# New slots, opening and end for a Mamba-style block with LoRA, and LoRA tables summed on GpSimd

## The chip, the cores and the metric

The kernel runs on the 8 cores of one Trainium2 chip, the same program on each. A core computes 128 of the 1024 tokens (2 sequences of 512): core 4b + c has chunk c of sequence b. The metric is the device time in microseconds of the slowest core.

## The reference

An attention-free mixer is followed by a layer norm, a dense layer with LoRA and a second layer norm. All data are float32. Cut to what matters:

```python
h = x * rsqrt(mean(x * x) + EPS) * norm_w
proj = h @ in_proj_w.T                       # gate 8192, hidden 8192, B 1024, C 1024, dt 128
hBC = silu(causal_conv(hBC, conv_w, conv_b)) # 4 taps over the tokens
dt = softplus(dt + dt_bias); A = -exp(A_log)
M = (C . B) * exp(segsum(A * dt))            # per head, inside a chunk of 128 tokens
y = M @ (hid * dt) + (C . state) * exp(A_cs) + Dp * hid
yg = y * silu(gate)
y = group_rmsnorm(yg) * gnorm_w              # 8 groups of 1024 channels
x = layernorm(x + x + y @ out_proj_w.T)
A_eff = gate_n @ lora_A; B_eff = gate_n @ lora_B      # 16 tables of rank 32
x = layernorm(x + x @ kernel + bias + B_eff(A_eff x) + lora_B_shared(lora_A_shared x))
```

## The kernel before

**Tiles.** A core holds its own 128 tokens and the (up to) 384 before them, zeros where there are none. The 128 heads form 8 groups of 16; a group `g` has ten tiles of 128 channels, `t` = 0 (B), 1 (C, own tokens only) and 2 to 9 (hidden). Tile `n = 10 g + t` is one *slot* of the program. The four compute engines and the SP queue each have a stream of their own, written out by hand as a loop over slots, and meet only in semaphores.

**A tile.** SP loads its weights (`load_tile`), ScalarE casts them to a rounded high part (`split_tile`), GpSimd takes the rest as a low part (`tile_lo`). TensorE multiplies in three products for each of four slices, high by high, high by low, low by high (`project`, lines 364 to 366), into one of two PSUM banks. ScalarE applies the last tap (`conv_last`, line 635), VectorE the three others (`conv_rest`, line 793), ScalarE silu (`conv_silu`, line 648). `project(n)` waits until `conv_rest(n - 2)` has freed its bank. A hidden tile is then turned by TensorE two slots later (`turn_hidden`, line 421), scaled by VectorE (`take_hidden`, `hin`, line 808), and three slots after its projection multiplied for the earlier chunks (`form_past`, line 448).

**A half group.** After four hidden tiles TensorE forms the own-chunk products (`form_own`, line 461, in slots 8 and 2) with the decay matrices `dec`, which come by a broadcast load from DRAM, a subtraction on GpSimd (on VectorE for group 0, `difference`), magnitude and exponential on ScalarE (lines 666 and 670, for the next group in slots 7 and 8) and the product with `cbm` on VectorE (`times_cross`). VectorE adds the parts and applies the gate (lines 836 to 856), ScalarE casts the high part of the gated output (`y_hi`, line 684) and squares it (`squares`, line 675), VectorE makes the low part (`y_lo`, line 863) and sums squares (`reduce_squares`). In the kernel before `y_hi`, `squares` and `y_lo` of a group's first half stand in slot 0 of the next group, those of the second half in slots 4 and 5. Output weights come in pairs of tiles: `load_out` on SP, `split_out` on ScalarE (line 621), `out_lo` on GpSimd (line 1062), `project_out` on TensorE in slots 3, 5, 7, 9 of the next group. Each group's output is scaled by its norm factor and added to `acc` by VectorE (`add_out`, line 894).

**Opening.** After two projections (dt and B) VectorE computes softplus by a polynomial of nine steps (line 926), with taps of tiles in between, then the cumulative sums (`s_cs`), and ScalarE the decays; `turn_decays` and `turn_inputs` on TensorE bring them into `tmq`, which `take_hidden` needs.

**LoRA.** A selector `lsel` of four slices (the core's gate values spread over a repeated identity, line 1104) is multiplied with the four slices of `lora_a` and `lora_b` (`lora_factor`, line 500, after the projections of slots 6 and 7), ScalarE copies each result (line 738), and four products (`lora_product`, line 509, slots 9 to 12) are added into `weff` by VectorE (`take_product`). The tables are loaded in slots 2 and 3 of SP's stream, behind the write of the decays.

**End.** TensorE forms the last group's products and its four output pairs. After the last `add_out` VectorE takes mean and variance, subtracts the mean, TensorE (kept busy by four products with zeros, line 592) transposes the result, ScalarE copies it, and four products with `weff` (line 602) follow; then bias, a second norm and the store.

The order of each engine's work around the change is the order of the calls in these slot loops; nothing is planned at run time.

## Time and profile before

| | us |
|---|---|
| median of 3 runs (511.16 to 512.38) | 511.16 |
| the profiled execution | 511.37 |
| its span on the slowest core (core 5) | 509.5 |
| TensorE busy in the span | 464.2 (91%) |
| VectorE busy | 344.7 (68%) |
| ScalarE busy | 273.6 (54%) |
| GpSimd busy | 272.4 (53%) |
| mean granted TensorE clock, cores 0 to 7 | 0.952 to 0.962 of full |

The profile is of one execution. PE is TensorE, DVE VectorE, ACT ScalarE, POOL GpSimd, SP the queue that issues loads. A timeline row has the start from the span's beginning, the time it takes, the engine, the line, the operation with the tiles it writes and reads, and how many are merged (xN); a bracket gives the idle time of the engine before it and what ended that. A matmul on float32 data is recorded as two instructions.

### The profile page before, as it was taken

To read this page: it belongs to the slowest core of one execution; us is meant where nothing else is said; L and a number is where in the kernel's file an instruction comes from. 1 tells how busy PE (TensorE), PEld (TensorE's weight loads), DVE (VectorE), ACT (ScalarE), POOL (GpSimd) and SP (SyncE) were. 2 spreads that over 40 slices of the span, in tenths; PEclk is the share of its full clock that TensorE was granted. 3 is DMA by queue.
4 is the path that set the end of the run, shared out by engine and by line. 5 is a ranking of instruction groups with operands and counts; after the bars stand their busy time and mean duration, and the time that the engine had idled before them with its cause. 6 is when DMAs were issued, how large, how long until landed. Compare 5 with 4: busy or idle time off the path is not lost.

```text
span 509.5 us, 7693 instructions; the slowest of 8 cores (504.2 to 509.5 us)
## 1 busy us (share of the span) xinstructions
PE 464.2 (91%) x2711; PEld 385.7 (76%) x2711; DVE 344.7 (68%) x538; ACT 273.6 (54%) x445; POOL 272.4 (53%) x234
## 2 busy tenths in 40 slices
PE   7847799799989999899989998999989998999674
PEld 3636667578878888788878887888878887888541
DVE  2493666678495877686686849586767767786543
ACT  4525544754764558365746486456737483643410
POOL 5503434367535882578355854587247825654701
PEclk9797999999998999899989999999989998999879
DMA  7409981177324954497517832474328532551000
GB/s 221 142 12 239 278 337 44 56 214 226 125 85 119 253 124 124 118 217 204 125 46 227 224 131 78 158 219 138 126 104 219 196 125 61 156 185 54 1 22 21
DMA packets 39093, 73.27 MB, mean 144 GB/s; under 512 B 4144, under 2 KB 12736, under 8 KB 38672
## 3 DMA queue, kind: packets, MB, share of 16 engines
q1 hardware_dynamic: 38640, 72.18, 49.0%
q10 hardware_dynamic: 288, 0.52, 0.4%
q8 instruction: 22, 0.36, 0.3%
q0 software_dynamic: 128, 0.09, 0.2%
q14 instruction: 15, 0.12, 0.1%
HBM read 72.38 MB, written 0.39 MB: 143 GB/s over the span
## 4 chain that ended last, share of the span: by engine, by line
PE 52%; DVE 26%; ACT 12%; issue 7%; DMA 1%; POOL 1%; DVEq 0%; POOLq 0%; ACTq 0%
DVE conv L793 14%; PE bank L364 10%; PE bank L365 10%; PE bank L366 10%; PE bank L434 8%; PE bank L448 4%; ACT conv L635 3%; DVE ygl L863 3%; DVE hin L808 3%; PE bank L461 3%; ACT dec L670 3%; ACT dec L666 3%; PE bank L421 2%; PE bank L412 2%; PE bank L500 1%
## 5 line engine op out<-in xcount | busy, mean ns | idle before, releaser
L793 DVE SCALAR_TENSOR_TENSOR conv<-bank,ctab,conv 128x511 f32<-128x511 f32 (+3 forms) x240 | 169.9, 708 | 125.1 <-ACT conv L635 119.3
L1056 POOL TENSOR_TENSOR wcl<-rawc,wch 128x512 fp32r<-128x512 f32 x77 | 99.0, 1287 | 92.7 <-ACT wch L615 92.7
L364 PE MATMUL bank<-hTh,wch 128*128 128x512 f32 x292 | 123.8, 424 | 3.6 <-DVE conv L793 1.9
L365 PE MATMUL bank<-hTl,wch 128*128 128x512 f32 x292 | 116.9, 401 | 0.0
L366 PE MATMUL bank<-hTh,wcl 128*128 128x512 f32 x292 | 116.5, 399 | 0.0
L1070 POOL TENSOR_SCALAR dT<-conv,ctab 128x128 f32<-128x128 f32 x64 | 61.1, 955 | 87.1 <-ACT conv L648 87.1
L635 ACT ACTIVATE conv<-bank,ctab 128x512 f32<-128x512 f32 x80 | 59.4, 743 | 82.0 <-PE bank L366 81.8
L648 ACT ACTIVATE conv<-conv 128x512 f32<-128x512 f32 x64 | 40.5, 632 | 87.6 <-DVE conv L793 87.6
L1062 POOL TENSOR_TENSOR wol<-rawo,woh 128x1024 fp32r<-128x1024 f32 x30 | 71.2, 2374 | 24.9 <-ACT woh L621 24.9
L434 PE MATMUL bank<-hTo,wgt 128*128 128x128 f32 x512 | 73.3, 290 | 0.0
L434 PEld LDWEIGHTS bank<-hTo,wgt 128*128 128x128 f32 x512 | 66.2, 203 | 3.6 <-issue 3.5
L364 PEld LDWEIGHTS bank<-hTh,wch 128*128 128x128 f32 x292 | 56.5, 194 | 14.4 <-DVE conv L793 2.1
L366 PEld LDWEIGHTS bank<-hTh,wcl 128*128 128x128 f32 x292 | 56.0, 192 | 13.7
L448 PE MATMUL bank<-cbT,hin 128*128 128x128 f32 x384 | 54.7, 279 | 12.7 <-DVE hin L808 12.7
L365 PEld LDWEIGHTS bank<-hTl,wch 128*128 128x128 f32 x292 | 56.3, 193 | 10.2
L448 PEld LDWEIGHTS bank<-cbT,hin 128*128 128x128 f32 x384 | 48.1, 192 | 14.1 <-DVE hin L808 13.4
L615 ACT CAST wch<-rawc 128x512 fp32r<-128x512 f32 x77 | 46.8, 609 | 0.7 <-DMA rawc<-w_tiles 0.7
L808 DVE TENSOR_TENSOR hin<-bank,tmq 128x512 f32<-128x512 f32 x64 | 43.5, 681 | 3.6 <-PE bank L421 3.6
L421 PEld LDWEIGHTS bank<-id_sb,conv 128*128 128x128 f32 x256 | 31.9, 141 | 12.0 <-issue 4.2
L421 PE MATMUL bank<-id_sb,conv 128*128 128x128 f32 x256 | 38.7, 274 | 1.0 <-DVE cbm L816 1.0
L621 ACT CAST woh<-rawo 128x1024 fp32r<-128x1024 f32 x30 | 31.1, 1038 | 0.0
L1078 POOL TENSOR_TENSOR dec<-dec,tmq 128x512 f32<-128x512 f32 x28 | 29.3, 1059 | 0.0
(112 smaller groups left out, 523.5 us busy)
## 6 DMA issues: line engine op xcount, KB each, us to landing
rawc<-w_tiles SPq DMA_DIRECT2D x73, 256.0 KB, 4.4
wgt<-w_gate SPq DMA_DIRECT2D x64, 256.0 KB, 3.3
rawo<-w_out SPq DMA_DIRECT2D x30, 512.0 KB, 4.7
dec<-cs_scr SPq DMA_DIRECT2D x16, 512.0 KB, 6.5
ecsb<-ecs_scr SPq DMA_DIRECT2D x16, 256.0 KB, 6.8
wcc<-w_c SPq DMA_DIRECT2D x8, 256.0 KB, 7.5
lab<-lora_a SPq DMA_DIRECT2D x1, 1024.0 KB, 11.0
lab<-lora_b SPq DMA_DIRECT2D x1, 1024.0 KB, 14.3
```

The lines of the kernel that those rows point to most:

```text
L364: nc.tensor.matmul(out_, wh, xh, start=first, stop=False)
L365: nc.tensor.matmul(out_, wh, xl, start=False, stop=False)
L366: return nc.tensor.matmul(out_, wl, xh, start=False, stop=last)
L421: ins = nc.tensor.transpose(o[:, c * P:(c + 1) * P], conv[:, n % NCV, c * P:(c + 1) * P], id_sb[:, :])
L434: ins = nc.tensor.matmul(gbank[:, q * P:(q + 1) * P], wgt[:, k % NGW, kd, :], hTo[:, kd, HIST:], start=(kd == 0), stop=(kd == KD - 1))
L448: ins = nc.tensor.matmul(past[:, q * P:(q + 1) * P], src[:, c * P:(c + 1) * P], cbT[:, c * P:(c + 1) * P], start=(c == 0), stop=(c == PRE ...
L635: nc.scalar.activation(conv[:, n % NCV, 0:n_out], bank[(n + 1) % 2][:, skip:skip + n_out], ACT.Identity, scale=tab(g, w + TAPS - 1), bias= ...
L793: V.scalar_tensor_tensor(out=o, in0=i, scalar=tab(g, w + TAPS - 1 - s), in1=o, op0=ALU.mult, op1=ALU.add).then_inc(done, 1)
L808: V.tensor_tensor(hin[:, k % NIN, :].rearrange("p (c h n) -> p c h n", c=NC, h=2), bank[2 + i % 2][:, :].rearrange("p (c h n) -> p c h n", ...
L1056: G.tensor_tensor(wcl[:, i % NW].rearrange("p k n -> p (k n)"), rawc[:, i % NRAW, :], wch[:, i % NW].rearrange("p k n -> p (k n)").bitcast ...
L1062: G.tensor_tensor(wol[:, q % 2, :], rawo[:, q % 2, :], woh[:, q % 2, :].bitcast(F32), ALU.subtract).then_inc(wo_lo, 1)
L1070: G.tensor_scalar(dT[:, k % CT, :], conv[:, n % NCV, OWN:], tab(k // CT, CD + k % CT), None, ALU.mult).then_inc(skp, 1)
```

## The change

`y_hi`, `squares` and `y_lo` of a first half move into slot 9 of their own group (ScalarE and VectorE), those of the second half into slots 3 and 4, and each of the four tiles signals by itself. The group's additions and gate follow directly in slots 8 and 2. The fourth output pair moves from slot 9 of the next group to slot 1 of the one after (its cast and difference to slot 9), except for the last two groups. The opening, slots 0 to 5 of group 0, is written out anew on every engine. At the end, the last squares are summed on TensorE without VectorE's reduction; the transposes take `acc` before the mean is subtracted, and the mean comes back through the column sums of `weff` (a product with a matrix of ones, `sum_columns`); the zero products go. The LoRA tables are loaded before the write of the decays; GpSimd multiplies their four slices by the gates (`scale_factor`, two instructions of 1024 columns a table) and adds them to one (`add_factor`), and one product with a plain selector takes the place of four. The diff, cut to its core:

```diff
-        pe_, pp, prelu, pdt = (gy[:, i * SEQ:(i + 1) * SEQ] for i in range(4))
+        pe_ = sq[:, 0:SEQ]
+        pp, prelu, pdt = (gy[:, i * SEQ:(i + 1) * SEQ] for i in range(1, 4))
...
# SP
+                if g == 1:
+                    sp.wait_ge(dm0, h + 1)
...
             load_tile(6)
+            sp.dma_start(la, lora_a).then_inc(s_la, 16)
+            load_tile(7)
+            sp.dma_start(lb, lora_b).then_inc(s_lb, 16)
...
+            for k in range(CT // 2, CT - 1):
+                load_gate(k)
             sp.wait_ge(s_cs, NC)
...
-                    if t in (6, 8):
-                        load_out(g * NPAIR + (t - 6) // 2)
+                    if t == 6:
+                        load_out(g * NPAIR)
+                    if t == 0 and g > 0:
+                        load_out((g - 1) * NPAIR + 1)
...
 # TensorE
+            def sum_last(where):
+                pe.wait_ge(red, 2 * NG - 1)
+                pe.wait_ge(sqd, 2 * NG)
+                parts = [sqs[:, LAST % 2 * 2, :]] + [sq[:, HALF + q * P:HALF + (q + 1) * P] for q in range(CT // 2)]
+                for i, part in enumerate(parts):
+                    ins = nc.tensor.matmul(where, part, onec[:, :], start=(i == 0), stop=(i == len(parts) - 1))
+                ins.then_inc(nrm, 1)
+            def sum_columns():
+                pe.wait_ge(hev, NHID)
+                for k in range(KD):
+                    ins = nc.tensor.matmul(bank[2][:, :], onesm[:, :], weff[:, k, :],
+                                           start=(k == 0), stop=(k == KD - 1))
             def lora_factor(i):
-                for k in range(KD):
-                    ins = nc.tensor.matmul(bank[7][:, :], lsel[:, k, :], (la, lb)[i][:, k, :],
-                                           start=(k == 0), stop=(k == KD - 1))
+                pe.wait_ge(s_ladd, 2 * (i + 1))
+                nc.tensor.matmul(bank[7][:, :], lsel, (la, lb)[i][:, 0, :], start=True, stop=True
+                                 ).then_inc(s_ab, 1)
...
             project(0)
+            project(1)
+            for k in range(CT // 2):
+                gate_tile(k)
+            project(2)
+            cross(0)
+            project(3)
+            project(4)
+            project(5)
+            turn_decays()
+            turn_inputs()
+            turn_hidden(0)
+            gate_tile(4)
+            turn_hidden(1)
+            gate_tile(5)
...
-                    if g > 0 and t in (3, 5, 7, 9):
+                    if g > 0 and t in (3, 5, 7):
                         project_out((g - 1) * NPAIR + (t - 3) // 2)
+                    if g > 1 and t == 1:
+                        project_out((g - 1) * NPAIR - 1)
...
+            form_own(2 * LAST + 1, 0, CT // 2 - 1)
+            form_past(NHID - 1)
+            form_own(2 * LAST + 1, CT // 2 - 1, CT // 2)
             pe.wait_ge(sgd, 2 * NG)
             sum_squares(LAST - 1, gbank[:, 0:1]).then_inc(nrm, 1)
+            sum_columns()
             project_out(LAST * NPAIR + 1)
             project_out(LAST * NPAIR + 2)
+            project_out(LAST * NPAIR + 3, (0,))
             pe.wait_ge(nev, LAST)
+            sum_last(gbank[:, 0:1])
+            project_out(LAST * NPAIR + 3, (1,))
-            for _ in range(4):
-                zero_product(bank[2])
-            pe.wait_ge(s_x1, 1)
+            pe.wait_ge(accs, NG)
...
 # ScalarE
             conv_last(1)
+            split_tile(4)
+            conv_silu(0)
+            conv_silu(1)
+            gate_silu(0)
             conv_last(2)
+            split_tile(5)
+            take_cross(0)
+            conv_last(3)
+            conv_silu(2)
+            split_tile(6)
+            conv_last(4)
             act.wait_ge(s_cs, NC)
...
-                    if g > 0 and t in (0, 4):
-                        y_hi(2 * (g - 1) + t // 4)
-                        squares(2 * (g - 1) + t // 4)
+                    if t == 9:
+                        y_hi(2 * g)
+                        squares(2 * g)
+                    if g > 0 and t == 3:
+                        y_hi(2 * g - 1)
+                        squares(2 * g - 1)
...
+                    if g > 0 and t == (7 if g == LAST else 9):
+                        split_out(g * NPAIR - 1)
...
 # VectorE
-                if steps == 4:
+                if steps == 3:
                     dve.wait_ge(s_const, N_CONST * 16)
                     conv_rest(0)
-                if steps == 7:
                     conv_rest(1)
+                if steps == 8:
+                    conv_rest(2)
...
-            conv_rest(2)
+            conv_rest(3)
             dve.wait_ge(s_dec, PRE)
             V.tensor_tensor(pdtd, pdec, pdt[:, 0:OWN], ALU.mult).then_inc(s_dtd, 1)
+            mask_cross(0)
+            conv_rest(4)
...
+            take_hidden(0)
+            take_hidden(1)
+            conv_rest(5)
+            difference(0)
+            difference(1)
 ...
                     if t == 8:
                         take_own(2 * g)
                         take_past(2 * g)
-                    if t == 9:
                         add_parts(2 * g)
                         apply_gate(2 * g)
...
+                    if t == 9:
+                        y_lo(2 * g)
+                    if g > 0 and t == 4:
+                        y_lo(2 * g - 1)
...
+            V.scalar_tensor_tensor(out=acc[:, :], in0=colsum, scalar=nmr[:, 0:1], in1=acc[:, :],
+                                   op0=ALU.mult, op1=ALU.add).then_inc(s_r2, 1)
...
 # GpSimd
+            def scale_factor(i, h):
+                pool.wait_ge((s_la, s_lb)[i], 16)
+                o = (la, lb)[i][:, 2 * h:2 * h + 2, :]
+                G.tensor_tensor(o, o, lg[:, 2 * h:2 * h + 2].unsqueeze(2).to_broadcast([P, 2, D]), ALU.mult
+                                ).then_inc(s_lmul, 1)
+            def add_factor(i):
+                t = (la, lb)[i]
+                pool.wait_ge(s_lmul, 2 * (i + 1))
+                G.tensor_tensor(t[:, 0:2, :], t[:, 0:2, :], t[:, 2:4, :], ALU.add).then_inc(s_ladd, 1)
+                pool.wait_ge(s_ladd, 2 * i + 1)
+                G.tensor_tensor(t[:, 0, :], t[:, 0, :], t[:, 1, :], ALU.add).then_inc(s_ladd, 1)
...
+                    if n in (2, 3):
+                        scale_factor(0, n - 2)
+                    if n == 4:
+                        add_factor(0)
+                    if n in (5, 6):
+                        scale_factor(1, n - 5)
+                    if n == 6:
+                        add_factor(1)
```

## Rows read from the trace of the kernel before

**Rows 1.** TensorE timeline, cross products of groups 0, 1 and 7: start, us, operation.

```profile
39.94 2.08 PE L412 MATMUL bank<-cT,bT 128*128 128x128 f32 x8 [7.05 <-ACT cT L648]
...
104.09 1.16 PE L412 MATMUL bank<-cT,bT 128*128 128x128 f32 x8
...
433.19 1.05 PE L412 MATMUL bank<-cT,bT 128*128 128x128 f32 x8
```

**Rows 2.** TensorE timeline: slot 8 of group 3, then slot 2 of group 4.

```profile
242.33 1.10 PE L461 MATMUL bank<-dec,hin 128*64 128x128 f32 x16
...
244.27 0.48 PE L364 MATMUL bank<-hTh,wch 128*128 128x512 f32 x1
...
261.42 0.94 PE L448 MATMUL bank<-cbT,hin 128*128 128x128 f32 x6 [1.64 <-DVE hin L808]
...
262.28 1.73 PE L461 MATMUL bank<-dec,hin 128*64 128x128 f32 x16
...
265.67 0.62 PE L364 MATMUL bank<-hTh,wch 128*128 128x512 f32 x1
```

**Rows 3.** Busy time by stretch: us, busy us per engine, granted clock, DMA share, GB/s.

```profile
15.00:104.00 89.00, 73.11 (x381) 56.20 (x381) 56.81 (x93) 45.93 (x72) 31.07 (x28) 0.93 0.52 155
...
20.00:40.00 20.00, 11.04 (x68) 9.45 (x66) 16.20 (x29) 8.46 (x16) 1.52 (x2) 0.93 0.12 30
...
263.50:264.00 0.50, 0.50 (x7) 0.17 (x3) 0.42 (x2) 0.09 (x1) 0.50 (x1) 0.50 0.00 0
```

**Rows 4.** TensorE timeline: tiles 7, 9 and the next group's first, group 3.

```profile
239.74 0.40 PE L364 MATMUL bank<-woh,ygh 128*128 128x512 f32 x1
...
251.96 0.39 PE L364 MATMUL bank<-woh,ygh 128*128 128x512 f32 x1
...
253.35 0.60 PE L421 MATMUL bank<-id_sb,conv 128*128 128x128 f32 x4
...
257.26 0.60 PE L421 MATMUL bank<-id_sb,conv 128*128 128x128 f32 x4
```

**Rows 5.** ScalarE timeline, slots 8 and 9 of group 3.

```profile
245.47 1.28 ACT L670 ACT_TABLE_LOAD   x1
...
248.68 0.76 ACT L635 ACTIVATE conv<-bank,ctab 128x512 f32<-128x512 f32 x1
...
253.80 1.28 ACT L684 ACTIVATE ygh<-gy,ctab 128x128 fp32r<-128x128 f32 x4 [0.19 <-DVE gy L856]
...
254.98 0.61 ACT L675 ACTIVATE sq<-gy 128x512 f32<-128x512 f32 x1
```

**Rows 6.** Groups by line, whole span: busy us, mean ns, idle before.

```profile
L793 DVE SCALAR_TENSOR_TENSOR conv<-bank,ctab,conv 128x511 f32<-128x511 f32 (+3 forms) x240 | 169.9, 708 | 125.1 <-ACT conv L635 119.3
...
L1056 POOL TENSOR_TENSOR wcl<-rawc,wch 128x512 fp32r<-128x512 f32 x77 | 99.0, 1287 | 92.7 <-ACT wch L615 92.7
...
L1062 POOL TENSOR_TENSOR wol<-rawo,woh 128x1024 fp32r<-128x1024 f32 x30 | 71.2, 2374 | 24.9 <-ACT woh L621 24.9
...
L500 PE MATMUL bank<-lab,zz 128*128 128x512 f32 x16 | 7.2, 592 | 0.0
```

**Rows 7.** Line 926 (polynomial) on VectorE: duration ns min/median/max.

```profile
L926 DVE SCALAR_TENSOR_TENSOR gy<-gy x9: 681/691/1757, 22.5 to 32.4; 128x512 f32<-128x512 f32 x9
```

**Rows 8.** TensorE timeline, the end.

```profile
477.95 0.80 PE L364 MATMUL bank<-woh,ygh 128*128 128x512 f32 x1 [3.98 <-DVE ygl L863]
...
489.66 0.79 PE L364 MATMUL bank<-wch,ygh 128*128 128x512 f32 x1 [3.80 <-DVE ygl L863]
...
498.71 0.60 PE L597 MATMUL bank<-id_sb,acc 128*128 128x128 f32 x4
...
499.99 3.70 PE L602 MATMUL bank<-weff,conv 128*128 128x512 f32 x8 [0.68 <-ACT conv L778]
```

**Rows 9.** VectorE timeline, the last addition of an output.

```profile
496.25 0.75 DVE L894 SCALAR_TENSOR_TENSOR acc<-bank,rg,acc 128x512 f32<-128x512 f32 x1 [0.72 <-POOL rg L1089]
```

**Rows 10.** GpSimd timeline, low part of the last group's first output weights.

```profile
472.01 2.38 POOL L1062 TENSOR_TENSOR wol<-rawo,woh 128x1024 fp32r<-128x1024 f32 x1 [0.51 <-ACT woh L621]
```

More of the change, by code:

```diff
@@ L450, in form_past, with form_own @@
                 ins.then_inc(yd, 1)
-            def form_own(a):
-                pe.wait_ge(hev, (a + 1) * CT // 2)
+            def form_own(a, first=0, last=CT // 2):
+                pe.wait_ge(hev, a * CT // 2 + last)
                 pe.wait_ge(mm, a + 1)
                 need(pe, p1, a)
-                for q in range(CT // 2):
+                for q in range(first, last):
                     k = a * CT // 2 + q
@@ L767, in _ @@
                         split_tile(NTILES + 2)
-                    if n > 2:
-                        conv_last(n)
-            y_hi(2 * LAST)
+                    conv_last(n)
             conv_silu(NTILES - 1)
-            squares(2 * LAST)
             split_out(LAST * NPAIR + 1)
@@ L776, in _ @@
             squares(2 * LAST + 1)
+            act.wait_ge(s_col, 1)
+            nc.scalar.copy(colsum, bank[2][:, :]).then_inc(s_colc, 1)
             act.wait_ge(s_x1T, 1)
```

204 lines of the change are left out of this document (91 added, 113 removed).

## The prediction

> **What bounds the kernel now.** I read the timeline of TensorE first, at the point that comes back once in every group of heads: the cross products of B and C (line 412). They start at 104.09 us in group 1 and at 433.19 in group 7 [rows 1], so a group takes (433.19 - 104.09) / 6 = 54.85 us. Nearly all of it is TensorE work without a gap. The one gap is at the group's third tile: the product with the earlier chunks waits 1.64 us for VectorE's `hin`, and after it the clock falls. The 16 own products and the gate tile up to the next projection take 265.67 - 262.28 = 3.39 us there, against 244.27 - 242.33 = 1.94 in the slot where the clock is up [rows 2]; the granted clock in between is 0.50, the 1.2 GHz level [rows 3]. The pattern stands at the start of each of groups 2 to 7, six times. So a boundary costs 1.64 idle and about 1.6 of half clock, 3.25 in all, and a group without it would be 51.6. Outside the groups two stretches are not bound by TensorE's work. In the opening, 15 to 104 us, it is busy for 73.1 of 89 us [rows 3], and 7.05 of the rest is one wait, for C of group 0 [rows 1]. At the end it stops twice, for 3.98 and 3.80 us, both times for the low part of the gated output, and restarts at half clock [rows 8].
>
> **The new slots.** TensorE does the same work per group; the fourth output pair (projection, ScalarE's cast, GpSimd's difference, its load) moves from slot 9 to slot 1 of the next group but one in TensorE's order, and `y_hi`, `squares` and `y_lo` of a first half move from the next group into slot 9. VectorE thus no longer has 2 us of `y_lo` before tile 0's taps, and TensorE has six output products, 253.35 - 251.96 = 1.39 us [rows 4], to do in slot 1 just before the wait of rows 2. By the order of the queues `hin` of the last tile is then ready with some 0.2 us to spare, so that wait goes.
>
> What is late next is ScalarE in slot 9, since the exponentials of the next group end in slot 8. Count from the end of tile 7's projection. Tap 0.8, VectorE's three taps 3 x 0.708 plus gaps = 2.3 [rows 6], silu 0.6, magnitude 1.0, table load 1.3, two exponentials 1.9, tap of tile 8 0.8, then the moved `y_hi` 1.3 and squares 0.6, the second table load 1.3, silu of tile 8 0.6 [rows 5] (the exponentials from the load's end to the tap, the magnitude as one of them, silu as squares). Passes in a row overlap by about 0.1, and tile 8's silu ends at 12.4. Behind it stand the moved cast of output weights 1.0, the gate's silu 0.6, the tap of tile 9 0.8, three taps 2.3 and a silu 0.6: 17.5. TensorE meanwhile has, from tile 7's end, 251.96 - 239.74 = 12.2 us to tile 9's end (the third pair stays there) and 257.26 - 253.35 = 3.9 for the next tile [rows 4]: 16.1. It waits 0.2 for tile 8 and about 1.2 for tile 9, 1.4 in all. The half clock I take as gone, since the stop is shorter than the 1.64 that brought it. A boundary thus gets 3.25 - 1.4 = 1.85 us shorter, and six of them 11.1. The bounds: nothing left to wait (19.5), or the old loss with the new wait, 1.4 + 1.6 = 3.0 (1.5).
>
> The other queues have room. On SP the load of output pair 1 goes from slot 8 to slot 0, behind GpSimd's difference of pair 3, and is needed three slots later; both tile loads behind it are needed three slots later too. GpSimd's difference of pair 3, 2.37 us [rows 6], falls into slot 9, where it now waits for ScalarE. If that cover went, tile 2's low part would be late by at most those 2.37.
>
> **The opening.** Tiles 3, 4 and 5 of group 0 are projected before the decays are ready, gates 0 to 3 fill the wait for tile 0's taps, and the cross product no longer stands behind a table load and the decays: the 7.05 goes. In its place tile 5 waits for the bank of tile 3, whose taps stand behind the polynomial, two more tiles of taps and the scans: about 3.5 us by laying the queues side by side. Further waits there: 1.2 for the second LoRA factor, 0.9 for the first write of `weff`, 2.1 at the start of group 1, where there is no output pair yet. That is 7.7 idle for the 15.4 of now (89 - 73.1, less 0.5 before the first projection): 7.7 gained. ScalarE has two table loads more; they are in that sum.
>
> The LoRA part: eight TensorE products, 16 records with 7.2 us [rows 6], become two, 1.8: 5.4 gained. The price is on GpSimd: four scalings of 1024 columns, two additions of 1024 and two of 512, by 2.37 and 1.29 each about 16.8 us, less 1.1 for the smaller selector. They stand between its tile differences, where it is idle for most of the opening. The tables are loaded before the write of the decays instead of behind it, when DMA is busy 12% [rows 3], so the 2 MB cost nothing, and GpSimd finds them.
>
> GpSimd's work is not free for VectorE. Of nine polynomial steps (median 691 ns) one took 1757 [rows 7], while GpSimd ran one difference of 512 columns, 1.29 us long [rows 6]: VectorE stood for 1.07. A scaling is twice as long. One that begins just ahead of the polynomial or the softplus sum, and one just ahead of the two differences of group 0's decays, delay the chain by up to 2.37 each; none of it is the other bound. I take 2.7. The Trainium skill (SBUF — State Buffer, section "SBUF: two separate sides") says that GpSimd and those VectorE ops that read two SBUF inputs share one pair of ports as an exclusive lock, held for a whole instruction by whoever starts first; the row of 1757 ns agrees. As an estimate by that rule, three scalings that start just ahead would cost 7.1 us in full, 4.4 more than my sum has.
>
> Two new waits have something behind them. The factor product in slots 6 and 7 waits for GpSimd's sums, and the transposition of the next tile stands behind it on TensorE; by the order of the queues the second sum is ready about when ScalarE has copied the first factor, which it waits for in any case. SP's load of group 1's decays now waits for the two differences of group 0, and the first output weights and tile 12 stand behind it, needed four slots later: nothing.
>
> The new stop of 3.5 to 6 us will be followed by half clock as now, 1.8 us for 2.1 now. Opening: 7.7 + 5.4 + 0.3 - 2.7 = 10.7, rounded to 11; bounds 6 to 15.5.
>
> **The end.** With `y_lo` of the first half made in slot 9, the first stop ends with GpSimd's low part of the weights, 472.01 + 2.38 = 474.4 [rows 10], not at 477.95 [rows 8]: 3.55, and six products at full clock save 1.3 more. The second stop, 3.80 and some 2.4 of half clock for twelve products, shrinks because each tile signals by itself; but the column sums, four products as long as the 3.70 of line 602 [rows 8], are put in TensorE's way there. I take 3.4 back and 0.3 gained by summing the squares ahead of the last tile: 3.1. Last, the transposes start right behind the last addition, 496.25 + 0.75 = 497.0 [rows 9], not at 498.71: 1.7, while the statistics and one more VectorE op of 0.75 lie beside the final products' 3.70. Sum 9.6. The four zero products that held the clock up are removed; if the 1.0 and 0.7 of idle that remain lower it, the final products lose up to 3.7. So 6 to 10.
>
> **The sum.** 11 + 11.1 + 9.6 = 31.7. The profiled execution took 511.37 (span 509.5, 1.9 around it), 0.2 over the median of 511.16: 511.37 - 31.7 = 479.7.
>
> **Rivals.** (a) *The clock falls in spite of all.* For it: any stop at the boundary has so far been followed by half clock, six times in six; against it, the new one is shorter and at another tile. Price 6 x 1.6 = 9.6: 489. (b) *GpSimd is in the way.* Two or three scalings hold VectorE in the opening and both factors come late, so that TensorE's saved 5.4 turns into a wait: 5 to 6 more, 485.5. This is also the case in which the LoRA part does nothing of what it says. (c) *No new stop.* If the second table load finishes beside the moved work and the port costs nothing, the boundaries give 8.4 more and the opening 2.7: 468.6. (d) *Slower than before.* ScalarE in slot 9 now has `y_hi` ahead of silu and tap of the next tiles, and `y_hi` waits for VectorE's gate, which waits for TensorE's own products. If VectorE is late there, ScalarE holds TensorE, which holds VectorE. With opening and end kept (20.6), the kernel is slower once each boundary loses over 3.25 + 20.6 / 6 = 6.7 us, five times the 1.4 found; at 7.6 it would be 517. Against it: VectorE idles several us in slot 8.
>
> **How the numbers follow.** Forecast 0.44 (its own range 475 to 484), (a) 0.20, (b) 0.16, (c) 0.13, (d) 0.05, and 0.02 for losses that just cancel. The range, 467 to 492, reaches to (c) below and past (a) with a part of (b) above; some 0.15 is left out, for (d) and for (a) and (b) together. A measurement of this kernel tells about 0.3% from no change, 1.5 us: faster 0.93, same 0.02, slower 0.05.
>
> **What would show it.** Right: line 412 of group 1 near 93 us; 53.0 us from one to the next; a stop of 1 to 1.4 us before the turn of tile 9 and none before the earlier-chunk products of slot 2; granted clock 1.0 at the boundaries; the last addition 8 us earlier behind tile 79 than now. Wrong: half clock at each boundary, the new factor product waiting over 2 us for GpSimd, polynomial steps of 2 to 3 us, or ScalarE idle for `y_hi` in slot 9.

## The result and the profile after

The changed kernel takes 487.8 us, the median of 4 runs (487.57 to 488.0), against 511.69 in the same comparison (4 runs, 511.16 to 512.38). The ratio is 0.9532, with a 95% interval of 0.9516 to 0.9549: 23.9 us less. I had forecast 31.7 less: 487.8 is inside the range that I stated, 467 to 492, but outside the 475 to 484 of the forecast itself. The slowest core (core 1) has a span of 485.6 us against 509.5. Ratios and intervals here and below leave out the runs in which the cores of one die were disturbed; medians do not.

I read the same points as before. First the timeline of TensorE at the cross products of groups 0, 1, 2 and 7, the counterparts of [rows 1], with the two stops of the opening and the two factor products among them:

```profile
30.27 0.94 PE L423 MATMUL bank<-cT,bT 128*128 128x128 f32 x7
...
43.33 0.80 PE L375 MATMUL bank<-hTh,wch 128*128 128x512 f32 x1 [6.26 <-DVE conv L846]
...
56.81 1.02 PE L531 MATMUL bank<-lab,zz 128*128 128x512 f32 x2
...
61.31 2.07 PE L445 MATMUL bank<-hTo,wgt 128*128 128x128 f32 x8 [2.37 <-DMA wgt<-w_gate]
...
66.64 1.02 PE L531 MATMUL bank<-lab,zz 128*128 128x512 f32 x2
...
95.52 1.13 PE L423 MATMUL bank<-cT,bT 128*128 128x128 f32 x8 [0.76 <-ACT cT L686]
...
150.27 0.94 PE L423 MATMUL bank<-cT,bT 128*128 128x128 f32 x7
...
416.03 1.05 PE L423 MATMUL bank<-cT,bT 128*128 128x128 f32 x8
```

From group 2 to group 7 a group takes (416.03 - 150.27) / 5 = 53.15 us. The first one, 150.27 - 95.52 = 54.75, has hardly moved from the 54.85 of [rows 1]. The boundary of groups 3 and 4, where [rows 2] had a wait of 1.64 and half clock behind it:

```profile
242.03 0.63 PE L432 MATMUL bank<-id_sb,conv 128*128 128x128 f32 x4 [0.34 <-ACT conv L686]
...
247.15 0.63 PE L432 MATMUL bank<-id_sb,conv 128*128 128x128 f32 x4 [1.01 <-ACT conv L686]
...
251.02 0.83 PE L459 MATMUL bank<-cbT,hin 128*128 128x128 f32 x6
251.77 1.09 PE L472 MATMUL bank<-dec,hin 128*64 128x128 f32 x16
```

The turns of the last two hidden tiles wait 0.34 and 1.01 us for ScalarE's silu. The products with the earlier chunks wait for nothing, and the 16 own products take 1.09 us where they took 1.73 [rows 2]. The stretches of the page, counterparts of [rows 3] (us, busy us of TensorE, its weight loads, VectorE, ScalarE and GpSimd, granted clock, DMA share, GB/s), show the clock at its upper level through all later groups and lower in the opening than the 0.93 of before:

```profile
15.00:95.52 80.52, 70.13 (x370) 55.45 (x370) 58.81 (x90) 47.50 (x72) 45.06 (x34) 0.90 0.57 170
...
100.00:450.00 350.00, 340.98 (x2154) 291.53 (x2153) 259.07 (x400) 208.34 (x335) 207.28 (x171) 1.00 0.53 157
```

The end, the counterpart of [rows 8]: output products behind tile 79, the column sums, the sums of squares, the transposes and the final products.

```profile
457.28 0.50 PE L375 MATMUL bank<-woh,ygh 128*128 128x512 f32 x1 [0.48 <-POOL wol L1117]
...
463.38 3.68 PE L523 MATMUL bank<-weff,onesm 128*128 128x512 f32 x8
466.49 0.80 PE L375 MATMUL bank<-woh,ygh 128*128 128x512 f32 x1
...
470.49 1.03 PE L514 MATMUL bank<-onec,sq 128*128 128x1 f32 x8
...
473.24 0.66 PE L635 MATMUL bank<-id_sb,acc 128*128 128x128 f32 x4 [0.92 <-DVE acc L947]
474.57 5.20 PE L640 MATMUL bank<-weff,conv 128*128 128x512 f32 x8 [0.68 <-ACT conv L831]
```

The two stops of 3.98 and 3.80 us are gone, but the eight final records take 5.20 us, against 3.70 [rows 8]. So it is on six of the eight cores (5.09 to 6.17 us); cores 4 and 6, with the same two waits ahead, have 3.70.

Where the 23.9 us come from, slowest core against slowest core: up to the cross of group 1, 104.09 - 95.52 = 8.6; from there to the cross of group 7, 329.10 - 320.51 = 8.6; from there to the end, 76.3 - 69.6 = 6.7. The forecast had 11, 11.1 and 9.6.

The core matters in the opening. Up to the cross of group 1 the eight cores took 89.55, 89.64, 90.16, 91.56, 93.30, 94.02, 95.19 and 95.52 us; the time is that of the last. The four late ones are not late for one reason. Cores 1 and 3 begin late (first cross at 30.3, the others at 26.9 to 28.9) and wait 2.4 and 2.0 us for a gate's load, as in the row at 61.31. The other two (cores 5 and 7) have a stop of 2.2 and 1.9 us at tile 4, which has its cause in the polynomial; the section on the new LoRA part in the combination shows it.

### The profile page after: what moved, and what is told of

Read it like the earlier page. It is cut to its first block, busy times and chain, and to the rows that moved or that the text cites. A ratio compares the mean times of both kernels' runs of the same rounds, so it can differ in the third digit from the quotient of the medians.

```text
span 485.6 us, 7694 instructions; the slowest of 8 cores (478.2 to 485.6 us)
## 1 busy us (share of the span) xinstructions
PE 452.4 (93%) x2705; PEld 373.9 (77%) x2705; DVE 346.0 (71%) x540; ACT 276.8 (57%) x448; POOL 274.7 (57%) x239
## 4 chain that ended last, share of the span: by engine, by line
PE 56%; ACT 16%; DVE 16%; issue 5%; DMA 4%; SPq 1%; POOL 1%; POOLq 0%; ACTq 0%; DVEq 0%
PE bank L375 11%; PE bank L377 11%; PE bank L376 11%; DVE conv L846 10%; PE bank L445 8%; PE bank L459 5%; ACT conv L673 4%; PE bank L432 4%; DMA wgt<-w_gate 3%; ACT conv L686 2%; ACT dec L708 2%; ACT woh L659 2%; PE bank L472 2%; ACT ygh L722 1%; DVE gy L981 1%
## 5 line engine op out<-in xcount | busy, mean ns | idle before, releaser
L1125 POOL TENSOR_SCALAR dT<-conv,ctab 128x128 f32<-128x128 f32 x64 | 49.0, 765 | 98.9 <-ACT conv L686 98.4
L445 PE MATMUL bank<-hTo,wgt 128*128 128x128 f32 x512 | 69.6, 281 | 2.5 <-DMA wgt<-w_gate 2.4
L445 PEld LDWEIGHTS bank<-hTo,wgt 128*128 128x128 f32 x512 | 62.8, 194 | 5.3 <-issue 2.7
L376 PEld LDWEIGHTS bank<-hTl,wch 128*128 128x128 f32 x292 | 56.5, 193 | 10.4
L459 PE MATMUL bank<-cbT,hin 128*128 128x128 f32 x384 | 53.4, 276 | 0.6 <-DVE hin L861 0.6
L432 PEld LDWEIGHTS bank<-id_sb,conv 128*128 128x128 f32 x256 | 30.4, 140 | 23.2 <-DVE hin L861 15.3
```

What stands on the lines that cost most here:

```text
L376: nc.tensor.matmul(out_, wh, xl, start=False, stop=False)
L432: ins = nc.tensor.transpose(o[:, c * P:(c + 1) * P], conv[:, n % NCV, c * P:(c + 1) * P], id_sb[:, :])
L445: ins = nc.tensor.matmul(gbank[:, q * P:(q + 1) * P], wgt[:, k % NGW, kd, :], hTo[:, kd, HIST:], start=(kd == 0), stop=(kd == KD - 1))
L459: ins = nc.tensor.matmul(past[:, q * P:(q + 1) * P], src[:, c * P:(c + 1) * P], cbT[:, c * P:(c + 1) * P], start=(c == 0), stop=(c == PRE ...
L1125: G.tensor_scalar(dT[:, k % CT, :], conv[:, n % NCV, OWN:], tab(k // CT, CD + k % CT), None, ALU.mult).then_inc(skp, 1)
```

## The experiments

My theory at this point: the slots do what was predicted; the new end is worth little beyond them, because the clock falls before the final products; the LoRA part gives back on the port what it saves on TensorE. The rivals: the LoRA part is a real gain, or the loads hold the opening. Twelve runs tell these apart. Each is compared with the kernel before, on the same chip.

### The slots alone

The kernel before with the new slots only: opening, end and LoRA as they were.

```diff
-                    if g > 0 and t in (0, 4):
-                        y_hi(2 * (g - 1) + t // 4)
-                        squares(2 * (g - 1) + t // 4)
+                    if t == 9:
+                        y_hi(2 * g)
+                        squares(2 * g)
+                    if g > 0 and t == 3:
+                        y_hi(2 * g - 1)
+                        squares(2 * g - 1)
```

> The kernel before with the new slots alone (output pair 3 in slot 1, high and low parts of the gated output in slots 9, 3 and 4), its own opening, LoRA and end. Theory: the slots are worth what they cost TensorE at the boundaries, 54.85 to 53.15 us a group, 10 us over six, and the first stop of the end, 4.9: about 496.5 us; cross products of group 1 still near 104, a stop of 1.0 before tile 9's turn, clock up. Rival: the gain of the slots needs the new opening, or the half clock comes back: above 503.

Measured: 500.45 us, ratio 0.9798 (0.9763 to 0.9833). Two crosses on its slowest core, groups 3 and 4:

```profile
214.42 1.05 PE L416 MATMUL bank<-cT,bT 128*128 128x128 f32 x8
...
253.00 0.63 PE L425 MATMUL bank<-id_sb,conv 128*128 128x128 f32 x4 [0.33 <-ACT conv L656]
...
258.11 0.63 PE L425 MATMUL bank<-id_sb,conv 128*128 128x128 f32 x4 [1.01 <-ACT conv L656]
...
267.57 1.05 PE L416 MATMUL bank<-cT,bT 128*128 128x128 f32 x8
```

The period is 267.57 - 214.42 = 53.15, with the same two stops, so the whole change of the period belongs to the slots. From the cross of group 7 to the end it takes 69.8 us, against 69.6 with the new end. The slots alone make the end 6.5 us shorter; everything that was written for the end adds 0.2, or 1.75 once a zero product keeps the clock up (below: 68.05). The total is 4 us above the 496.5 expected, between it and the rival's 503. On this core the opening is longer than before: the product ahead of the cross of group 1 waits 3.35 us for VectorE's `weff` (before, one at 96.02 waits 1.09), and the cross stands at 105.73, 1.6 later, and takes 2.08 us, half clock. Why was not tried.

### The old LoRA products in the changed kernel

```diff
-                nc.tensor.matmul(bank[7][:, :], lsel, (la, lb)[i][:, 0, :], start=True, stop=True
-                                 ).then_inc(s_ab, 1)
+                for k in range(KD):
+                    ins = nc.tensor.matmul(bank[7][:, :], lsel[:, k, :], (la, lb)[i][:, k, :],
+                                           start=(k == 0), stop=(k == KD - 1))
+                ins.then_inc(s_ab, 1)
```

> The changed kernel with the LoRA part of before: eight factor products on TensorE, no scaling or adding on GpSimd, tables loaded early as in the change. Theory: the scans take 1.4 instead of 4.0 us and the two differences 2.4 instead of 3.5, which gives 3.7 back, and TensorE's factor products take 5.1 more: about 489 us, 1 to 2 over the changed kernel. Rival A, GpSimd costs VectorE nothing that matters: 493. Rival B, GpSimd's work costs more than TensorE saves: 485 or less.

Measured: 487.04 us, ratio 0.9531 (0.9497 to 0.9566). The changed kernel has 0.9532: in this setting the whole LoRA part is worth nothing that can be told. The scans of the opening (line, count, shortest, median and longest in ns) say what the port costs. First the changed kernel, then this one, both on core 1:

```profile
L994 DVE TENSOR_TENSOR_SCAN hin<-cbm,hin x4: 393/920/2050, 36.6 to 40.2; 128x128 f32<-128x128 f32 x4
```

```profile
L996 DVE TENSOR_TENSOR_SCAN hin<-cbm,hin x4: 392/408/1425, 35.6 to 37.6; 128x128 f32<-128x128 f32 x4
```

In the changed kernel a scaling on GpSimd begins at 36.66 us and takes 2.03, and one of the four scans takes 2.05 where one alone takes 0.39. The four together take 4.04 us, against 2.40 here, where one (1.43) still stands beside a difference of 512 columns. From the first cross to tile 5's projection, which waits for all this, six cores of the changed kernel take 13.1 to 13.4 us and two, which already wait at tile 4, about 15; with the old products every core takes 11.1 to 11.2.

### The cast of the fourth output pair later

The changed kernel with the cast of output weights that had moved into slot 9 placed behind tile 9's tap instead of ahead of it.

```diff
-                    if g > 0 and t == (7 if g == LAST else 9):
+                    if g == LAST and t == 7:
                         split_out(g * NPAIR - 1)
...
+                    if 0 < g < LAST and t == 9:
+                        split_out(g * NPAIR - 1)
```

> The changed kernel with ScalarE's cast of output pair 3 behind the last tap of tile 9 instead of ahead of it (groups 1 to 6). Theory: the 1.0 us stop before tile 9's turn hangs on ScalarE's queue, of which this cast is 1.0: it falls to about 0.1 to 0.3, the group takes 52.3 us instead of 53.15, and the whole about 482.8. Rival: another wait takes its place (GpSimd's difference of that pair now comes later, and the low part of tile 2 behind it): 487 to 488.

Measured: 481.73 us, ratio 0.9432 (0.9391 to 0.9472). The crosses of groups 2 and 7 stand at 146.65 and 407.73, a period of 52.22. The group of all turns (busy us, mean ns, idle us before by what ended it) had 9.0 us of waiting for ScalarE in the changed kernel (first line); here the second:

```profile
L432 PE MATMUL bank<-id_sb,conv 128*128 128x128 f32 x256 | 38.8, 274 | 9.8 <-ACT conv L686 9.0 <-DVE cbm L869 0.7
```

```profile
L432 PE MATMUL bank<-id_sb,conv 128*128 128x128 f32 x256 | 38.8, 274 | 3.9 <-ACT conv L686 2.7 <-DVE cbm L871 0.7
```

So the new stop is ScalarE's queue in slot 9, as predicted, and one cast of 1.04 us in it was worth about 0.9 us in each boundary.

### One zero product before the transposes

```diff
             project_out(LAST * NPAIR + 3, (1,))
+            for _ in range(1):
+                zero_product(bank[3])
```

> The changed kernel with one product of zeros on TensorE between the last output product and the transposes at the end. Theory: the final four products take 3.7 us instead of 5.2, since the clock no longer falls in them: 1.5 us less, 486.3. Rival: one product does not hold the clock, the products stay at 5.2, the time within 0.3 of 487.8.

Measured: 486.3 us, ratio 0.9504 (0.9476 to 0.9533). The end of its TensorE timeline:

```profile
472.34 1.02 PE L556 MATMUL bank<-zero 128*128 128x512 f32 x2
473.42 0.65 PE L637 MATMUL bank<-id_sb,acc 128*128 128x128 f32 x4
474.75 3.70 PE L642 MATMUL bank<-weff,conv 128*128 128x512 f32 x8 [0.68 <-ACT conv L833]
```

The wait of 0.92 is filled and the final products are back at 3.70, on all eight cores. That accounts for the 1.5 us (0.0028 of 511 by the ratios), though the two intervals overlap.

### The second scaling one step later

```diff
-                    if n in (2, 3):
-                        scale_factor(0, n - 2)
+                    if n == 2:
+                        scale_factor(0, 0)
...
+                        scale_factor(0, 1)
```

> The changed kernel with one edit: the second scaling of the first factor is issued on GpSimd one step later, behind the tile_lo that it stood ahead of, so that no scaling of 2 us stands beside the first tiles' scans. Theory, port: the four scans that took 4.04 us in the changed kernel (393 ns alone, up to 2,050 ns beside a scaling) fall to 2.4 to 2.8 us, the stop at the first projection (6.26 us) falls by 1.2 to 1.8 us, and the first cross of group 1 comes 1 to 2 us earlier in the median of the cores: about 486.3 us. Rival, the stop moves: tile 8's load and the gate's load end last in group 1's opening, so the cross stays within 0.5 us and the time is 487.8.

Measured: 487.05 and 489.67 us, too few runs for a ratio. Its slowest core:

```profile
L994 DVE TENSOR_TENSOR_SCAN hin<-cbm,hin x4: 397/398/424, 39.4 to 40.4; 128x128 f32<-128x128 f32 x4
```

The delay is gone from the scans, which fell below the range expected (1.37 us for all four; three other cores have 2.40). The time did not follow. From the first to the second cross this core takes 66.3 us, and the median of the eight is 66.0 against 63.8 in the changed kernel. On six of the eight the second factor's product now takes 1.85 to 2.05 us, half clock, in place of 1.02 to 1.10. On the other two, this core among them, it waits 2.30 and 3.96 us for GpSimd's sum, behind the scaling that was moved. And on four cores the *first* scaling, which the edit did not move, stands beside the polynomial, whose five middle steps take 5.9 to 6.2 us in place of 3.9 to 4.5 on the others. So the stop was taken out at one place, another of the same kind stayed, and a wait and the clock came in behind it: this run does not price the port.

### Tile 8's load first

```diff
+            load_tile(8)
             sp.wait_ge(s_cs, NC)
...
-                    if 2 < n < NTILES + CT // 2 - 5:
+                    if 3 < n < NTILES + CT // 2 - 5:
```

> The changed kernel with one edit: the load of tile 8 is issued on SyncE ahead of the wait for the decays, instead of behind it. In the changed kernel ScalarE waited 4.34 us for this load, and the exponentials of group 0 and the half clock behind them stood that much later. Theory, the load holds the opening: ScalarE's wait goes, the first cross of group 1 comes 1 to 3 us earlier, 485 to 486.8 us. Rival, the same DMA queues bring the decays later by as much, or the gate's load ends last: within 0.7 us of 487.8.

Measured: 486.25 us, ratio 0.9516 (0.9497 to 0.9534), an interval that overlaps the changed kernel's. ScalarE's wait of 4.34 us for this load is gone, and this is what took its place:

```profile
53.93 0.63 ACT L687 ACTIVATE conv<-conv 128x512 f32<-128x512 f32 x1 [3.98 <-DVE conv L847]
```

It waits for VectorE's taps instead. The load was not what held it. The time lies in the range that the theory gave, 485 to 486.8, but for another reason, or by the spread of the opening.

### One column of the sums

The zero product of above, and of the column sums' four products only the first; the sums over the other three slices of the weights are left out.

```diff
-                for k in range(KD):
-                    ins = nc.tensor.matmul(bank[2][:, :], onesm[:, :], weff[:, k, :],
-                                           start=(k == 0), stop=(k == KD - 1))
+                ins = nc.tensor.matmul(bank[2][:, :], onesm[:, :], weff[:, 0, :],
+                                       start=True, stop=True)
```

> The changed kernel with one zero product ahead of the final transposes, as in the run of the zero product (486.3 us), and with the first of the four column-sum products (each of 512 columns, in one bank) kept in every use: the sums over the other three slices of the weights are left out. Eight products in all at the end become two, which prices them: they took 3.68 us on TensorE. Theory, the last chain is VectorE's and the sums stand beside it: no change, 486.0 to 486.6. Rival, the last group's y waits for TensorE in the turn: up to 2.8 us less, 483.5.

Measured: 484.73 us, ratio 0.9484 (0.9468 to 0.9499). It begins the output product behind the sums 2.6 us sooner after their start (463.86 - 463.32 against 466.49 - 463.38), but then:

```profile
463.32 1.10 PE L522 MATMUL bank<-weff,onesm 128*128 128x512 f32 x2
463.86 0.79 PE L375 MATMUL bank<-woh,ygh 128*128 128x512 f32 x1
...
467.26 0.50 PE L375 MATMUL bank<-wch,ygh 128*128 128x512 f32 x1 [1.45 <-DVE ygl L917]
```

A wait of 1.45 appears for VectorE's low part. From the cross of group 7 to the end it takes 67.2 us against 68.05 with all four. So the sums stand mostly in a wait and cost about 0.9 us: more than the theory's nothing, less than the rival's 2.8. The rest of the difference in the medians lies ahead of the end, where the two kernels are the same, and is spread of the opening.

### The gains together, with the old LoRA products

Old products, late cast, zero product, tile 8 first.

```diff
+            load_tile(8)
...
-                nc.tensor.matmul(bank[7][:, :], lsel, (la, lb)[i][:, 0, :], start=True, stop=True
+                for k in range(KD):
+                    ins = nc.tensor.matmul(bank[7][:, :], lsel[:, k, :], (la, lb)[i][:, k, :],
...
+            for _ in range(1):
+                zero_product(bank[3])
...
+                    if 0 < g < LAST and t == 9:
+                        split_out(g * NPAIR - 1)
```

> The slots, opening and end of the changed kernel with the LoRA products as before, y's last cast behind the last convolution of ScalarE, one zero product ahead of the final transposes, and tile 8's load ahead of the decays. If the gains add (6.1 from the cast, 1.5 from the zero product, 0.8 from the LoRA tables, 0 to 2 from the load) the time is 477.5 to 479.5. If the second stop of the end or the opening's loads take them back, it stays at the 481.7 of the late cast alone.

Measured: 478.86 us, ratio 0.9366 (0.9350 to 0.9381). This is the lowest ratio of the study, 1.7% below the changed kernel's; two later runs cannot be told from it. The gains add: the single ratios are lower by 0.0100 (cast), 0.0028 (zero product), 0.0016 (tile 8) and 0.0001 (LoRA), 0.0145 in all, the combination's by 0.0166.

### The feed-forward weights later

```diff
-                    if n == 4:
+                    if n == 8:
                         sp.dma_start(weff[:, :, :], ffn_w).then_inc(s_kern, 16)
```

> The changed kernel with one edit: the load of the feed-forward weights (1,024 KB in one load) is issued in slot 8 of the first group and not in slot 4. In the changed kernel the DMA engines' share is 0.98 to 1.10 in every stretch from 45 to 65 us, a gate load ends a stop of 2.37 us there on the slowest core (1.35 us on the one of the run with the later scaling), and ScalarE waits 4.3 us for tile 8. Theory, the loads bound the opening of the slow cores: with a megabyte (some 3 us at 350 GB/s) out of this stretch the gate's wait goes, the half clock behind it goes too, and the first cross of group 1 comes 1.5 to 4 us earlier on the slowest core: 484 to 486.3 us. Rival, the engines' own chain (exponentials, SiLU of the LoRA's slot) bounds it: within 0.7 us of 487.8.

Measured: 489.62 us, ratio 0.9572 (0.9535 to 0.9609). The megabyte is out of the busy stretch, and with it every wait for a gate's load, yet no gain is seen. Core 6, the slowest of cores 4 to 7, waits for ScalarE's copy of the first factor, and half clock follows:

```profile
65.06 1.85 PE L531 MATMUL bank<-lab,zz 128*128 128x512 f32 x2 [1.91 <-ACT rab L792]
```

The theory that this load bounds the opening falls. The loads are at most one of several chains that end close together.

### The gains together, with the new LoRA part

The same as two sections above, but with the changed kernel's LoRA part.

```diff
-                for k in range(KD):
-                    ins = nc.tensor.matmul(bank[7][:, :], lsel[:, k, :], (la, lb)[i][:, k, :],
-                                           start=(k == 0), stop=(k == KD - 1))
+                nc.tensor.matmul(bank[7][:, :], lsel, (la, lb)[i][:, 0, :], start=True, stop=True
```

> The run of the combination (478.86 us: y's last cast behind ScalarE's last convolution, a zero product ahead of the final transposes, tile 8's load ahead of the decays), but with the changed kernel's LoRA part (scalings and adds on GpSimd, two single products) in the place of the eight products. If the LoRA part is worth nothing on the path, 478.3 to 479.5; if the locked scans cost the opening what the late scaling was to give back, 480 to 481; if the six products saved count once the rest is out of the way, 476 to 477.5.

Measured: 481.1 us, ratio 0.9412 (0.9395 to 0.9429). The intervals of the two combinations do not overlap: the LoRA part costs 0.0046 of 511, 2.3 us. The second factor's product on the slowest core of each, first with the new part, then with the old:

```profile
66.56 1.46 PE L532 MATMUL bank<-lab,zz 128*128 128x512 f32 x2 [1.89 <-ACT rab L795]
```

```profile
63.32 3.60 PE L533 MATMUL bank<-lab,zz 128*128 128x512 f32 x8
```

The old product stands without a gap at full clock. The new one waits 1.89 us for ScalarE's copy of the first factor and is partly at half clock. The stretches there (columns as above) say the same. With the new part:

```profile
62.00:66.00 4.00, 2.67 (x12) 1.82 (x10) 2.95 (x4) 3.41 (x6) 3.12 (x3) 1.00 1.10 343
66.00:70.00 4.00, 3.44 (x12) 2.48 (x12) 3.83 (x7) 2.13 (x4) 2.11 (x2) 0.65 0.80 290
```

With the old:

```profile
62.00:66.00 4.00, 4.00 (x14) 2.29 (x13) 2.86 (x5) 1.95 (x4) 1.95 (x2) 1.00 0.81 306
66.00:70.00 4.00, 4.00 (x33) 3.02 (x32) 3.26 (x3) 1.10 (x2) 2.75 (x4) 1.00 0.59 201
```

From the first to the second cross, in us, over the eight cores:

```
                      shortest   median   longest
changed kernel          62.4      63.8      65.4
old LoRA in it          63.0      64.0      64.4
combination, old        63.0      64.0      64.3
combination, new        62.6      64.8      68.4
```

With the new part the eight cores fall into two groups: cores 2, 4 and 7 take 62.6 to 63.1 us, the other five 64.6 to 68.4. What parts them stands 30 us earlier. The five middle steps of the polynomial and the first scaling on GpSimd, on core 0 (66.7 us), with tile 4's projection behind them:

```profile
27.35 6.14 DVE L986 SCALAR_TENSOR_TENSOR gy<-gy,sq 128x512 f32<-128x512 f32 x5
27.36 2.42 POOL L1145 TENSOR_TENSOR lab<-lab,lg 128x1024 f32<-128x1024 f32 x1 [1.51 <-DMA lab<-lora_a]
35.77 0.50 PE L376 MATMUL bank<-hTh,wch 128*128 128x512 f32 x1 [2.22 <-DVE conv L851]
```

And on core 2 (62.6 us), where tile 4 does not wait:

```profile
26.54 3.97 DVE L986 SCALAR_TENSOR_TENSOR gy<-gy,sq 128x512 f32<-128x512 f32 x5
25.16 1.89 POOL L1145 TENSOR_TENSOR lab<-lab,lg 128x1024 f32<-128x1024 f32 x1
```

On those five GpSimd waits 1.4 to 2.3 us for the table `lora_a`, so its scaling starts beside these steps and not ahead of them; they take 5.7 to 6.3 us, and tile 4 waits 2.1 to 2.6. On the three GpSimd waits 0.64 or less and the steps take 4.0 to 4.7. With the old part they take 3.6 on every core, and no core stops at tile 4. So the new part has two prices: this hold-up of VectorE, about 2 us (64.6 to 65.1 on the three cores whose second product still takes 1.10), and on two of its cores the clock (66.7 and 68.4, with second products of 1.46 and 2.05). No run moves the first scaling behind the polynomial, so its price is read from these cores and not from an edit.

Without either price the new part is 0.9 to 1.4 us shorter than the old part's median. The 68.4 is of a core that had begun early, the latest second cross of that run, at 96.39 us, of one with 66.7; with the old part the latest is at 94.03. The slowest of eight cores sets the time, so the spread costs more than the best core gains.

### The old combination with the weights' load later

```diff
-                    if n == 4:
+                    if n == 8:
                         sp.dma_start(weff[:, :, :], ffn_w).then_inc(s_kern, 16)
```

> The combination with the old LoRA products (478.86 us) and the feed-forward weights' load in slot 8. If the loads bound the opening, 475.5 to 477.5 us; if not, 478.3 to 479.3.

Measured: 478.92 us, ratio 0.9375 (0.9360 to 0.9390), the same as without it. No effect of the load is seen in either setting.

### The new LoRA part with both its prices mended

```diff
                 need(pe, s_abc, i)
+                for _ in range(2 if i == 0 else 0):
+                    zero_product(bank[7])
                 nc.tensor.matmul(bank[7][:, :], lsel, (la, lb)[i][:, 0, :], start=True, stop=True
...
-                    if n in (2, 3):
-                        scale_factor(0, n - 2)
+                    if n == 2:
+                        scale_factor(0, 0)
...
+                        scale_factor(0, 1)
```

> The combination with the new LoRA part (481.10 us), with the second scaling of the first factor one step later (as in the run of the later scaling) and two zero products (some 0.85 us each at full clock) ahead of the first factor's product, so that TensorE has 1.7 of the 5.2 us back that the six products less had left it. Theory, two prices: the locked scans put the first projection 1.9 to 4 us later behind the first cross (13.0 to 15.2 us against 11.2 with the old products), and the emptier stretch behind it drops the clock on some cores, where the second factor's product takes 1.5 to 2.05 us in the place of 1.02. With both mended the first projection starts 11.2 to 12 us behind the first cross, the second factor's product takes 1.02 to 1.1 us on every core, and the time is 477 to 478.9 us. Rival 1, the clock falls anyway, as in the run of the later scaling (2.04 us on most cores): 481 to 483. Rival 2, ScalarE's chain from the tables to SiLU sets the stretch whatever TensorE does: 478.9 to 480.

Measured: 480.06 us over 5 runs (478.29 to 480.27), ratio 0.9386 (0.9365 to 0.9408), between the two combinations and told apart from neither. The time that the theory gave, 477 to 478.9, missed. In the trace both mends work: the second factor's product takes 1.02 to 1.10 us on all eight cores, and on five of them the stretch from the first to the second cross is 62.6 to 62.8. On the other three it is 64.7 to 66.4. Those are the cores on which GpSimd waits longest for `lora_a` (1.45 to 2.83 us, elsewhere not at all) and the first scaling stands beside the polynomial: five steps of 6.1 to 6.3 us, tile 4 waiting (2.28 us on core 1), and half clock at that tile already. The slowest core (core 7) is one of them, so this third price, which the edit left in, is the likely reason why the time missed. The new LoRA part as tried draws level with the eight products; whether it would gain with the first scaling moved too stays open.

## Why the prediction was right and wrong

**The boundaries: right, with one of six missed.** Predicted were stops of 0.2 and 1.2 us, full clock, and 53.0 us a group; measured 0.34, 1.01, full clock and 53.15, for five of the six. The slots alone give the same period and the late cast shows that it was ScalarE's queue. The step that failed is "the pattern stands at the start of each of groups 2 to 7, six times", taken over to the gain: group 1's own length is 54.75, so 1.75 us did not come there. Its first wait is one of 0.74 us at 106.59, for VectorE's `cbm`; what makes that late was not tried and stays open. With five periods that are 0.15 too long (0.8) it makes the 2.5 us between 11.1 and 8.6.

**The opening: 8.6 for 11.** On the slowest core of each kernel TensorE's idle time fell from 15.9 to 10.4 (89.09 - 73.20 and 80.52 - 70.13): 5.5, where I had 7.7. The LoRA products gave 7.2 - 2.0 = 5.2, as I had 5.4. But TensorE's other work, with 1.0 off the cross product, became 3.1 longer in busy time: the clock, 0.90 against 0.93. The step that failed is "half clock as now, 1.8 us for 2.1". I had one stop at tile 5, of 3.5 to 6 us, and it was 6.26 (4.5 with the old products); I did not have the second fall of the clock, which on this core follows the wait of 2.37 us for a gate's load at 61.31: the eight gate products behind it take 2.07 us. The term "I take 2.7" for the port was mis-sized little on this core: 1.6 in the scans (4.04 against 2.40), within 1.9 from the cross to tile 5, and 3.46 for the two differences where 2.35 was the length without scalings, 3.0 in all. It sits in the scans, though, and not in the polynomial. On cores 5 and 7 it does sit there, the sign that the prediction gave for being wrong ("polynomial steps of 2 to 3 us"): one step takes 2.27 and 1.96 us, the scaling of dt behind it 2.00 in place of 0.49, and tile 5 starts about 15 us behind the cross. The Trainium skill (SBUF — State Buffer, section "SBUF: two separate sides") lets GpSimd, where it starts first, hold the shared ports against a VectorE operation with two SBUF inputs for a whole instruction. The scan of 2,050 ns beside a scaling of 2.03 us agrees. The estimate of 7.1 us for three scalings is more than the 3.0 found on the slowest core.

**The LoRA part: the error of reasoning.** I counted 5.4 us of TensorE's busy time as gained because nothing seemed to wait there. The removed products stood beside other chains that end at nearly the same time: ScalarE's exponentials with its copy of the factor, VectorE's taps, and the gate's load. Of the 5.2 us removed, 1.9 had gone to the longer way from the cross to tile 5, and about 2 became a wait: for ScalarE's copy on five cores of the changed kernel (1.73 to 2.20 us), for a gate's load on two (2.00 and 2.37, the slowest two), for both on the last. With the old products no core has either wait. What was left went on the late cores to half clock or to the held-up polynomial. Rival (b) said that scalings hold VectorE in the opening and that the saved time "turns into a wait", for GpSimd. The first half came true; the wait is for others, since no factor product of the changed kernel waited for GpSimd's sums (two cores' did once a scaling was moved later).

**The end: 6.7 for 9.6.** The first stop gave 3.5, as predicted (3.55). From there to the last addition it gave 3.1, where 1.3 and 3.1 had been counted: 1.3 short, of which the column sums are 0.9. The last term, 1.7 for the early transposes, came out at 0.1, since the final products took 1.5 longer. That was the risk which the prediction named and left out of its sum ("if the 1.0 and 0.7 of idle that remain lower it, the final products lose up to 3.7"). It should have been in, as a term with a chance: behind 0.92 and 0.68 the final products took 5.09 to 6.17 us on six cores and 3.70 on two.

**The rivals.** (a) came true at places outside the boundaries, the opening and the end, and not at them. (b) came true in its mechanism, by the paragraph above. (c) did not happen, since the new stop is there. (d) did not either: the period shrank. The measured 487.8 lies between the 485.5 of (b) and the 489 of (a), but it is neither: it is the forecast less 2.5 at the boundaries, 2.4 in the opening and 2.9 at the end. That it fell inside the wide range owes as much to the width as to the working.

## What to carry to other kernels

Work taken off the engine that bounds the kernel is a gain only where the next chain is farther away than the work is long; lay the second and third chain beside it first. A product in a short wait can also hold the clock, as the zero product at the end does, so the cost of removing one is read from the stretch behind. When work moves to GpSimd, look on every core at what VectorE does while it runs: a load that lands 1 to 2 us later on some cores puts the same instruction beside another chain there. And on many cores compare the slowest, stage by stage: a change that helps some cores and upsets others can be a loss.

## What the runs showed of the hardware

A scan of 128 columns took 0.39 us alone and 2.05 us beside a GpSimd multiplication of 1024 columns (2.03 us). With that moved, an instruction of one tensor input ahead of the scans, the scaling of dt on VectorE (128x512), took 1.39 us where it took 0.49 on core 1 of the changed kernel; GpSimd's difference of 512 columns (1.46 us) ran over its start. Beside a scaling of 2.07 us (core 5 of the changed kernel) it took 2.00. A polynomial step of 0.69 us took 2.27 beside a scaling.

A stop of 1.01 us at the boundary of two groups was followed by full clock. One of 0.92 at the end, with 0.68 behind it, was followed by half clock on six cores of one execution (5.09 to 6.17 us for what takes 3.70) and by full clock on the other two. One zero product of 1.02 us in the place of the 0.92 kept it up on all eight.

A stop of 1.89 us before the same product brought 1.10 us for it on one core and 1.46 on another of the same run. The cores of one execution stand 3.4 us apart at the first cross of the changed kernel (26.94 to 30.29) and 6.0 us apart at the second.
